# RWKV time mixing on one Trainium2 chip: tokens in super-chunks of 512 with reloaded weights

## What was changed

The first stage now goes through 4 super-chunks of 512 tokens. Layer-norm sums, mixes and the four products work on 512 tokens at once, one after the other: a product fills all eight PSUM banks, one for each group of 128 output channels, and is read out before the next one begins. One buffer `mx` holds the three mixes in turn. `k_sb`, `v_sb` and `srl` are bf16 instead of f32. The exponentials, the scan and the division still work on 128 tokens at a time, four times in each super-chunk; `e_t` is now made in 8 instructions instead of 1, and the sigmoid in 24 pieces of 128x512. x is loaded straight into `acc`. Two weight slots take the four matrices in turn, so that each is loaded once in each super-chunk, 16 loads instead of 4. The stages behind are untouched. The diff, with removed lines left out:

```diff
+        s_dwb = en(nc.semaphore("s_dwb"))
...
+        SCW = 512
+        NSC = T // SCW
...
+            wsl_a = [e1(nc.sbuf_tensor(f"wsla{i}", [128, CC, C], BF16)) for i in range(2)]
...
+            xb = e1(nc.sbuf_tensor("xb", [128, CC, SCW], BF16))
+            xsq = e1(nc.sbuf_tensor("xsq", [128, CC, SCW], BF16))
+            ln1x = e1(nc.sbuf_tensor("ln1x", [128, CC, SCW + 1], BF16))
+            mx = e1(nc.sbuf_tensor("mx", [128, CC, SCW], BF16))
+            k_sb = e1(nc.sbuf_tensor("k_sb", [128, CC, SCW], BF16))
+            v_sb = e1(nc.sbuf_tensor("v_sb", [128, CC, SCW], BF16))
+            srl = e1(nc.sbuf_tensor("srl", [128, CC, SCW], BF16))
+            sry = e1(nc.sbuf_tensor("sry", [128, CC, SCW], BF16))
+            m1_sb = e1(nc.sbuf_tensor("m1_sb", [128, SCW], F32))
+            tA = e1(nc.sbuf_tensor("tA", [128, SCW], F32))
+            tB = e1(nc.sbuf_tensor("tB", [128, SCW], F32))
...
             @blk.gpsimd
             def _(g):
...
+                wsrc = [wk_d, wv_d, wr_d, wo_d]
+                for m in range(4 * NSC):
+                    if m >= 2:
+                        g.wait_ge(s_pe, MS(f"t:MAT{m - 2}"))
+                    g.dma_start(wsl_a[m % 2][:],
+                                wsrc[m % 4].rearrange("(cc p) d -> p cc d", p=128)
+                                ).then_inc(s_dwa if m % 2 == 0 else s_dwb, 16)
+
+            @blk.sync
+            def _(sy):
+                for s_ in range(NSC):
+                    if s_ >= 2:
+                        sy.wait_ge(s_dv, MS(f"v:xb{s_ - 2}"))
+                    sy.dma_start(acc[:, :, s_ * SCW:(s_ + 1) * SCW],
+                                 xv[:, :, s_ * SCW:(s_ + 1) * SCW]).then_inc(s_dx2[s_ % 2], 16)
...
             @blk.vector
             def _(v):
...
+                for s_ in range(NSC):
+                    ssl = slice(s_ * SCW, (s_ + 1) * SCW)
+                    if s_ >= 1:
+                        v.wait_ge(s_pe, MS(f"t:SQ1_{s_ - 1}"))
+                    v.wait_ge(s_dx2[s_ % 2], 16 * (s_ // 2 + 1))
+                    VS.do(lambda ssl=ssl: v.tensor_copy(xb[:], acc[:, :, ssl]), f"xb{s_}")
+                    VS.do(lambda: v.tensor_tensor(xsq[:], xb[:], xb[:], OP.mult), f"xsq{s_}")
+                    v.wait_ge(s_pe, MS(f"t:SQ1_{s_}"))
+                    VS.do(lambda: v.tensor_scalar_mul(m1_sb[:], pb[0][:], 1.0 / C))
+                    VS.do(lambda: v.tensor_tensor(tA[:], m1_sb[:], m1_sb[:], OP.mult))
+                    VS.do(lambda: v.scalar_tensor_tensor(pb[2][:], pb[1][:], 1.0 / C, tA[:], OP.mult, OP.subtract))
+                    VS.do(lambda: v.tensor_scalar_add(pb[2][:], pb[2][:], EPS), f"var1_{s_}")
+                    v.wait_ge(s_sc, MS(f"s:rstd1_{s_}"))
+                    if s_ >= 1:
+                        VS.do(lambda: v.tensor_copy(ln1x[:, :, 0:1], ln1x[:, :, SCW:SCW + 1]))
+                    for l in range(4):
+                        lsl = slice(s_ * SCW + l * L, s_ * SCW + (l + 1) * L)
+                        mbc = m1_sb[:, l * L:(l + 1) * L].unsqueeze(1).broadcast_to([128, CC, L])
+                        rbc = pb[2][:, l * L:(l + 1) * L].unsqueeze(1).broadcast_to([128, CC, L])
+                        VS.do(lambda lsl=lsl, mbc=mbc: v.tensor_tensor(w1[:], acc[:, :, lsl], mbc, OP.subtract))
+                        VS.do(lambda l=l, rbc=rbc: v.tensor_tensor(
+                            ln1x[:, :, 1 + l * L:1 + (l + 1) * L], w1[:], rbc, OP.mult))
+                    VS.ms[f"v:ln1_{s_}"] = VS.v
+                    VS.do(lambda: v.tensor_tensor(xsq[:], ln1x[:, :, 1:], ln1x[:, :, 0:SCW], OP.subtract))
+                    for cc in range(CC):
+                        VS.do(lambda cc=cc: v.scalar_tensor_tensor(
+                            mx[:, cc, :], xsq[:, cc, :], TMK(cc), ln1x[:, cc, 0:SCW], OP.mult, OP.add))
+                    VS.ms[f"v:mixk{s_}"] = VS.v
+                    v.wait_ge(s_pe, MS(f"t:MAT{4 * s_ + 0}"))
+                    for od in range(CC):
+                        VS.do(lambda od=od: v.tensor_copy(k_sb[:, od, :], pb[od][:]))
+                    VS.ms[f"v:kevac{s_}"] = VS.v
+                    for cc in range(CC):
+                        VS.do(lambda cc=cc: v.scalar_tensor_tensor(
+                            mx[:, cc, :], xsq[:, cc, :], TMV(cc), ln1x[:, cc, 0:SCW], OP.mult, OP.add))
+                    VS.ms[f"v:mixv{s_}"] = VS.v
+                    v.wait_ge(s_pe, MS(f"t:MAT{4 * s_ + 1}"))
+                    for od in range(CC):
+                        VS.do(lambda od=od: v.tensor_copy(v_sb[:, od, :], pb[od][:]))
+                    VS.ms[f"v:vevac{s_}"] = VS.v
+                    for cc in range(CC):
+                        VS.do(lambda cc=cc: v.scalar_tensor_tensor(
+                            mx[:, cc, :], xsq[:, cc, :], TMR(cc), ln1x[:, cc, 0:SCW], OP.mult, OP.add))
+                    VS.ms[f"v:mixr{s_}"] = VS.v
+                    for l in range(4):
+                        ksl = slice(l * L, (l + 1) * L)
+                        v.wait_ge(s_sc, MS(f"s:ea{s_}_{l}"))
+                        VS.do(lambda ksl=ksl: v.tensor_tensor(ev_t[:], e_t[:], v_sb[:, :, ksl], OP.mult))
+                        VS.do(lambda ksl=ksl: v.tensor_tensor(av_t[:], a_t[:], v_sb[:, :, ksl], OP.mult))
+                        if not (s_ == 0 and l == 0):
+                            VS.do(lambda: v.tensor_copy(P_ch[:, :, 0:1], P_ch[:, :, L:L + 1]))
+                            VS.do(lambda: v.tensor_copy(Q_ch[:, :, 0:1], Q_ch[:, :, L:L + 1]))
...
+                            VS.do(lambda cc=cc: v.tensor_tensor_scan(
+                                P_ch[:, cc, 1:], ewb[:, cc, :], ev_t[:, cc, :],
+                                P_ch[:, cc, 0:1], OP.mult, OP.add))
+                        for cc in range(CC):
+                            VS.do(lambda cc=cc: v.tensor_tensor_scan(
+                                Q_ch[:, cc, 1:], ewb[:, cc, :], e_t[:, cc, :],
+                                Q_ch[:, cc, 0:1], OP.mult, OP.add))
+                        VS.do(lambda: v.tensor_tensor(den[:], Q_ch[:, :, 0:L], a_t[:], OP.add), f"den{s_}_{l}")
+                        VS.do(lambda: v.tensor_tensor(w1[:], P_ch[:, :, 0:L], av_t[:], OP.add))
+                        v.wait_ge(s_sc, MS(f"s:rden{s_}_{l}"))
+                        VS.do(lambda: v.tensor_tensor(w1[:], w1[:], e_t[:], OP.mult))
+                        VS.do(lambda ksl=ksl: v.tensor_tensor(
+                            sry[:, :, ksl], srl[:, :, ksl], w1[:], OP.mult), f"sry{s_}_{l}")
+                    v.wait_ge(s_pe, MS(f"t:MAT{4 * s_ + 3}"))
+                    for od in range(CC):
+                        VS.do(lambda od=od, ssl=ssl: v.tensor_tensor(
+                            acc[:, od, ssl], acc[:, od, ssl], pb[od][:], OP.add))
+                    VS.ms[f"v:accev{s_}"] = VS.v
...
             @blk.scalar
             def _(s):
...
+
+                def emit_ea(s_, l):
+                    ksl = slice(l * L, (l + 1) * L)
+                    s.wait_ge(s_dv, MS(f"v:kevac{s_}"))
+                    if l >= 1:
+                        s.wait_ge(s_dv, MS(f"v:sry{s_}_{l - 1}"))
...
+                        SS.do(lambda cc=cc, ksl=ksl: s.activation(
+                            e_t[:, cc, :], k_sb[:, cc, ksl], AF.Exp))
+                    for cc in range(CC):
+                        SS.do(lambda cc=cc, ksl=ksl: s.activation(
+                            a_t[:, cc, :], k_sb[:, cc, ksl], AF.Exp, bias=U(cc)))
+                    SS.ms[f"s:ea{s_}_{l}"] = SS.v
+
+                def emit_rden(s_, l):
+                    s.wait_ge(s_dv, MS(f"v:den{s_}_{l}"))
...
+                    SS.do(lambda: s.activation(fl(e_t[:]), fl(den[:]), AF.Exp, scale=-1.0),
+                          f"rden{s_}_{l}")
+
+                for s_ in range(NSC):
+                    s.wait_ge(s_dv, MS(f"v:var1_{s_}"))
+                    SS.do(lambda: s.activation(pb[2][:], pb[2][:], AF.Ln))
+                    SS.do(lambda: s.activation(pb[2][:], pb[2][:], AF.Exp, scale=-0.5), f"rstd1_{s_}")
+                    emit_ea(s_, 0)
+                    s.wait_ge(s_pe, MS(f"t:MAT{4 * s_ + 2}"))
+                    for od in range(CC):
+                        SS.do(lambda od=od: s.activation(tB[:], pb[od][:], AF.Exp, scale=-1.0),
+                              f"sigread_{s_}" if od == CC - 1 else None)
+                        SS.do(lambda: s.activation(tB[:], tB[:], AF.Ln, bias=1.0))
+                        SS.do(lambda od=od: s.activation(srl[:, od, :], tB[:], AF.Exp, scale=-1.0))
+                    SS.ms[f"s:sig{s_}"] = SS.v
+                    emit_rden(s_, 0)
+                    for l in range(1, 4):
+                        emit_ea(s_, l)
+                        emit_rden(s_, l)
...
             @blk.tensor
             def _(t):
...
+                for s_ in range(NSC):
+                    t.wait_ge(s_dv, MS(f"v:xsq{s_}"))
+                    if s_ >= 1:
+                        t.wait_ge(s_dv, MS(f"v:accev{s_ - 1}"))
...
```

(90 more changed lines are left out.)

## The computation

```python
xx = concatenate([zeros, x[:, :-1]])                  # x one token earlier
xk = x * time_mix_k + xx * (1.0 - time_mix_k)         # xv, xr alike
k, v, r = xk @ W_key.T, xv @ W_value.T, xr @ W_receptance.T
sr = sigmoid(r)
# per channel and token, e = exp(k), a = exp(u + k):
#   y = (P + a * v) / (Q + a);  P = w * P + e * v;  Q = w * Q + e   (kept stable)
out = (sr * y) @ W_output.T
```

## Baseline

| what | before |
|---|---|
| time, median of 2 | 3219.5 us (3214.1 to 3224.9) |
| the profiled execution | 3216.9 us, span of the slowest core 3215.3 us |
| PE busy over the span | 1896.0 us (59%) |
| DVE busy | 1466.8 us (46%) |
| ACT busy | 327.3 us (10%) |
| mean granted TensorE clock, 0 to 1180 us | 0.66 |
| mean granted TensorE clock, 1180 to 3215 us | 0.88 |

### One profiled run, no edit

One profiled execution on the slowest core, in us unless ns is written; L12 is line 12 of the kernel. 1 busy time (PEld: TensorE's weight loads), 2 busy tenths in 40 slices (PEclk: granted clock), 3 DMA queues, 4 the chain that ended last, 5 costly groups with the idle time before them and its releaser, 6 DMA issues.

```text
span 3215.3 us, 29427 instructions; the slowest of 8 cores (3205.3 to 3215.3 us)
## 1 busy us (share of the span) xinstructions
PE 1896.0 (59%) x10782; PEld 984.6 (31%) x10912; DVE 1466.8 (46%) x2412; ACT 327.3 (10%) x543; POOL 57.4 (2%) x76
## 2 busy tenths in 40 slices
PE   0323232323232325886877787787778688687775
PEld 0323232323232203332333333333333233233332
DVE  1455545454545565223453444444354344345343
ACT  0111121112111100001000000000100100100000
POOL 0000000000000100000000000000000000000000
PEclk9766666667666657898998998898889998898897
DMA  7000000000000430002032032132122213212102
GB/s 119 8 7 14 7 7 7 14 7 8 7 14 1 68 51 15 7 1 33 14 46 33 14 46 33 14 46 33 22 38 37 36 20 46 33 14 46 26 1 105
DMA packets 69231, 88.12 MB, mean 27 GB/s; under 512 B 2480, under 2 KB 53696, under 8 KB 68048
## 3 DMA queue, kind: packets, MB, share of 16 engines
q0 software_dynamic: 51376, 69.33, 14.5%
q1 hardware_dynamic: 17712, 16.91, 1.7%
HBM read 146.95 MB, written 8.52 MB: 48 GB/s over the span
## 4 chain that ended last, share of the span: by engine, by line
PE 46%; DVE 11%; issue 2%; ACT 1%; DVEq 0%; DMA 0%; ACTq 0%; POOLq 0%
PE pc L602 16%; PE pc L628 14%; PE pc L616 13%; DVE sg L671 3%; DVE sg L670 3%; DVE h L672 2%; PE pc L567 2%; PE pc L586 1%; ACT sg L700 1%; PE pc L575 1%; DVE acc L644 1%; DVE h L641 1%; DVE sg L653 0%; DVE acc L679 0%; DVEq L36 0%
## 5 line engine op out<-in xcount | busy, mean ns | idle before, releaser
L602 PE MATMUL pc<-ln2x,wsl 128*128 128x512 bf16 x1882 | 511.8, 435 | 243.1 <-ACT sg L700 238.7
L628 PE MATMUL pc<-h,wsl 128*128 128x512 bf16 x1882 | 444.6, 395 | 135.5 <-DVE h L672 132.5
L670 DVE TENSOR_TENSOR sg<-sg,pc 128x512 f32<-128x512 f32 x240 | 165.0, 687 | 772.5 <-PE pc L616 753.0
L616 PE MATMUL pc<-ln2x,wsl 128*128 128x512 bf16 x1881 | 426.6, 380 | 2.2
L679 DVE TENSOR_TENSOR acc<-acc,pc 128x512 f32<-128x512 f32 x480 | 330.1, 688 | 168.8 <-PE pc L628 130.3
L602 PEld LDWEIGHTS pc<-ln2x,wsl 128*128 128x128 bf16 x1920 | 204.8, 109 | 549.2 <-issue 384.8
L295 PE MATMUL pb<-sry,wo_sb 128*128 128x128 bf16 x1024 | 97.6, 286 | 361.1 <-DVE sry L229 361.1
L628 PEld LDWEIGHTS pc<-h,wsl 128*128 128x128 bf16 x1920 | 186.9, 101 | 393.3 <-issue 206.0
L700 ACT ACTIVATE sg<-pc 128x512 f32<-128x512 f32 x240 | 143.4, 597 | 1588.5 <-PE pc L602 1016.6
L616 PEld LDWEIGHTS pc<-ln2x,wsl 128*128 128x128 bf16 x1920 | 188.0, 98 | 231.3 <-issue 4.9
L285 PE MATMUL pb<-mxk,wk_sb 128*128 128x128 bf16 x1024 | 87.8, 269 | 284.0 <-DVE mxr L198 284.0
(11 more groups left out here) (126 smaller groups left out, 1136.9 us busy)
## 6 DMA issues: line engine op xcount, KB each, us to landing
wsl<-gw POOLq DMA_DIRECT2D x15, 1024.0 KB, 10.0
wsl<-uw POOLq DMA_DIRECT2D x15, 1024.0 KB, 10.5
wsl<-dw POOLq DMA_DIRECT2D x15, 1024.0 KB, 9.3
x_ch<-x SPq DMA_DIRECT2D x16, 512.0 KB, 4.7
cb<-comb_dram POOLq DMA_DIRECT2D x16, 512.0 KB, 5.0
out<-acc SPq DMA_DIRECT2D x1, 8192.0 KB, 24.1
cw_sb<-cw POOLq DMA_DIRECT2D x1, 3072.0 KB, 27.6
wk_sb<-wk POOLq DMA_DIRECT2D x1, 2048.0 KB, 20.0
```

What stands on the lines that cost most here:

```text
L602: inst = t.matmul(pc4[tc][:], slot_ap(3 * e)[:, kc, ocI * 128:(ocI + 1) * 128], ln2x[:, kc, 2 + tc * 512: 2 + (tc + 1) * 512], start=(kc = ...
L616: inst = t.matmul(pc4[4 + tc][:], slot_ap(3 * e + 1)[:, kc, ocI * 128:(ocI + 1) * 128], ln2x[:, kc, 2 + tc * 512: 2 + (tc + 1) * 512], sta ...
L628: inst = t.matmul(pc4[(oc % 2) * 4 + tc][:], slot_ap(3 * e + 2)[:, kcI, oc * 128:(oc + 1) * 128], h[:, kcI, tc * 512:(tc + 1) * 512], star ...
L670: VS.do(lambda sl=sl, tc=tc: v.tensor_tensor(sl[:], sl[:], pc4[4 + tc][:], OP.mult))
```

## Expected

It took the first stage as one serial chain between engines: 243 us instead of 256 per 512 tokens, 52 less over the stage, plus 39 at the start, about 91 together. Forecast 3,128 us, range 3,080 to 3,172.

## Timing with the edit

The kernel now needs 3.9% less time.

| | before | after |
|---|---|---|
| time, median of all executions | 3225.2 us (10) | 3103.8 us (11) |
| ratio | | 0.9607, interval 0.9581 to 0.9633 |
| profiled execution, its time | 3216.9 us | 3102.1 us |
| profiled span, slowest core | 3215.3 us | 3100.6 us |
| first matmul | 60.8 us | 22.6 us |

The kernel became 3.9% faster. Both parts of the stage gained: its start (38.2 us) and its body (85.8 us), 124 us together. The page and the timeline of the kernel after show the two ends, which answer to the earlier trace rows (columns: start us, duration us, engine, line, operation, idle before).

A forecast was written before the change was run, and what follows sets the result against it.

The forecast's parts named there:

- this term at 23 us per 512 tokens (44 less 21): First stage, three mixes: eight instructions of 0.44 us for 128 columns become about 0.86 for 512, 21 us instead of 44.
- The start: Before the stage's first matmul: no wait for the last of four weights, start near 22 us instead of 60.8, 39 less.
- The sum of the new chain: First stage, per 512 tokens: all parts of the new serial chain add to 243 us against 256, 52 less over the stage.
- the product: 17.3 us each: TensorE, first stage: 64 matmuls of 512 columns at about 0.222 us plus 2 to 3 us cold start; 69 for four.
- the three later sub-chunks: Scan chain per 512 tokens: each of the other three needs exponentials, 7.9 us, then 19.3 from ev to sry; 82 in all.
- all sixteen exponentials: ScalarE, scan chain: each later sub-chunk needs its exponentials, now sixteen pieces, 7.9 us.
- The sums: First stage, layer-norm sums per 512 tokens: 6.7 us, within 30 us from casts to difference.
- the difference: First stage, after normalising, per 512 tokens: 2.9 us, within 30 us from casts to difference.
- about 78 us: TensorE, first stage before the change: what four chunks paid for matmuls per 512 tokens, against 69 after.
- the first sub-chunk with R: Scan chain: R product 17.3 us, then the first sub-chunk waits for the whole sigmoid, 17, plus 5.
- The prediction's strongest other side: TensorE stays at 1.2 GHz, bursts take 27 us instead of 17, kernel about 3,290 us; slower by over 2%: chance 0.05.
- Weight reloads: Weight loads in the first stage: they have 40 us or more of slack and stay hidden.

## Review

### Why the prediction was right, and 33 us short

The prediction was 3,128 us, a gain of 91; the median measured is 3103.8 us, 24 us less. The stage and its start gained 124 us where 91 were forecast, 33 more, and the untouched stages took 9 us more on the slowest core, which brings the two times nearer to each other by luck.

**The main cause.** The stage is one serial chain, in which VectorE is busy for half of the time (465 of 943 us after). The largest gain is fixed cost of VectorE's mixes, the `scalar_tensor_tensor` instructions that blend each token with the one before it, paid a quarter as often. A mix of 128 columns takes 351 ns and one of 512 columns 752 ns. With the three mixes alone cut back to 128 columns the stage of the changed kernel grew from 942.9 to 1031.3 us, 88.4 us, and the kernel stood at 0.988 of before instead of 0.961. That is as much as the body of the stage gained in all (85.8 us): the other gains, in casts, sums and the waits for three of the products, were given back behind R and the sigmoid. The prediction had this term at 23 us per 512 tokens (44 less 21); it measured 22 to 24. The two durations give a line of 1.04 ns per column with about 217 ns that do not depend on the width. The Trainium skill's page "VectorE: DVE Perf Modes", section "The TRN2 errata — SBUF-src ops pay a fixed extra latency per instruction", says that many small tiles pay the latency between instructions each time, and advises tiles of at least 512 elements; the trace agrees that a fixed part is paid per instruction (the 217 ns), and does not show what it is made of.

**The start.** The prediction gave 39 us for not waiting for all four matrices before the first matmul; 38.2 came (60.8 to 22.6 us). With that wait alone replaced in the kernel before, the stage ended 43.7 us earlier, so this part needed no super-chunks (the stretches of 512 tokens).

**The sum of the new chain, 243 us, against 235.8 measured.** This is where the 33 us lie. Four super-chunks give 29 us, and almost 5 more are a slip: the predicted start was the first matmul, but 4 x 243 counts the casts in front of it once more. The largest mis-sized term is the product: 17.3 us each was forecast, 15.5 to 16.8 measured. With the hand-over to the next engine K, V, R and output took 65.3 us of the path instead of 69, 4 us less per super-chunk. The forecast took 0.222 us per matmul from the later stages (426.6 us over 1,920 matmuls; the row counts 1,881), where the mean includes a lower clock (0.87 to 0.88 granted behind the stage); inside a group here the clock was granted in full after the first few us. The exponentials were the next, 2 us: the three later sub-chunks, the stretches of 128 tokens in which exponentials and scans still work, took 79.7 us instead of 82. The forecast priced all sixteen exponentials like those with a bias column, 401 ns; the eight without one take 309 ns. The sums took 5.6 instead of 6.7 us and the difference 2.4 instead of 2.9; the other terms came within 0.3 us.

**What the prediction had wrong about TensorE.** It wrote that four chunks "paid about 78 us" for the products before, and 69 after. Busy time is not path time. Before, R ended 3 us ahead of its first reader, and with R cut to an eighth the kernel before kept its time (ratio 1.002). After, VectorE waits for the sigmoid and so for R, and the same cut took 48 us off the stage. K, V and output took 64 us of the path per 512 tokens before and 48 after; R took none before and 17 after, most of it with scans beneath it. Together that is 64 against 65: no gain from the four products as a whole. The sum survived this because it priced the new chain from its parts, R and the sigmoid among them, and took the old one from the measured 256 us.

**Where gains went.** A product that fills all eight banks must be read out before the next begins. So the copies of K, once made while V ran, now stand alone, and the copies cost 6 us more per 512 tokens. R and the sigmoid, once beside the exponentials and scans, now last 34 us before the first sub-chunk's division; that sub-chunk's scans, 15.6 us, run beneath them, and the rest is given back. The prediction had this term right: 39 us for the first sub-chunk with R (17.3, 17 and 5), 39.2 measured. Leaving out two thirds of the sigmoid took 40 us off the stage.

**The way to lose.** The prediction's strongest other side was a TensorE that stays at half clock through separate groups, which would have made the kernel take 3,290 us. The trace has both levels in all four product groups of the super-chunk shown. Windows of the changed kernel (from and to, length, busy times, granted clock, DMA share, GB/s), in the K product and in the R product:

```profile
525.00:529.00 4.00, 3.93 (x11) 1.44 (x12) 0.00 (x0) 0.00 (x0) 0.00 (x0) 0.55 0.01 4
531.00:540.00 9.00, 9.00 (x44) 4.05 (x43) 0.00 (x0) 0.00 (x0) 0.00 (x0) 1.00 0.00 0
584.30:588.00 3.70, 3.70 (x9) 1.27 (x10) 3.18 (x6) 0.00 (x0) 0.00 (x0) 0.50 0.96 182
591.00:601.00 10.00, 10.00 (x47) 4.41 (x45) 7.18 (x12) 0.00 (x0) 0.00 (x0) 1.00 0.00 1
```

Each group comes after at least 13.5 us of idle, begins at about half (1.2 GHz, granted 0.50 to 0.55) and goes on at the full 2.4 GHz, so a group of 15.5 to 16.8 us pays for the slow part once. The kernel before paid it twice in each chunk of 128 tokens: in K (5.54 us, where V right behind it took 3.74) and in the output product (6.50 us, granted 0.50 in its first 3.6 us), 32 times over the stage instead of 16. The Trainium skill's page "TensorE: Matmul & The Clock Gate", section "What you observe", describes the same rise from about 107 ns to about 56 ns per 128-column matmul within a stream; the trace agrees: before, V's 64 matmuls took 3.58 us from V's start to R's, 56 ns each, and 35 fell into the first 3.6 us of an output product, about 103 ns each.

**Weight reloads.** Sixteen loads of 2 MB landed in a median of 17 to 19 us each, and no product of the stage waited for one: all waits of TensorE in the stage ended with VectorE.

### What to carry to other kernels

When a chain between engines is serial, count the instructions on it and their fixed cost first: making the mixes four times as wide was worth 88 us here, and making the matmuls four times as wide 8 us. Before pricing a product at its busy time, ask who waited for it: cutting seven eighths of the same R product was worth 0 us in one kernel and 48 us in the other. A larger stage needs its hidden work checked again, because what ran beside a neighbour may now stand alone.

### What was not expected of the hardware

- Cutting 1,024 matmuls of 512 columns into 4,096 of 128 with their own weight loads, in the same unbroken groups, cost only 7.9 us of TensorE time in 259 (3%). The rest by which the kernel before was slower on TensorE, 33 us, goes with its shorter and more numerous groups.
- The mixes (scalar_tensor_tensor, bf16 in and out, 512 columns) took 752 ns, 1.04 ns per further column, while the bf16 tensor_tensor of 4,096 columns took 2,300 ns, 0.56 ns per column. Width helped the first, the type did not: an f32 one of 512 columns, on PSUM and without a column of scalars, took 700 ns.
- An exponential of 128 columns took 309 ns without a bias column and 401 ns with one. The Trainium skill's page "ScalarE: Activation LUTs", section "What ACT_TABLE_LOAD costs", gives about 93 ns for each such pointer operand; the trace agrees with 92. Groups by line of the changed kernel:

```profile
L269 ACT ACTIVATE a_t<-k_sb,par_sb 128x128 f32<-128x128 bf16 x128 | 51.3, 401 | 11.8
L266 ACT ACTIVATE e_t<-k_sb 128x128 f32<-128x128 bf16 x128 | 39.6, 309 | 217.0 <-DVE k_sb L210 171.6 <-DVE sry L244 34.5 <-ACT e_t L266 0.7
```
